# A feed-forward / linear-attention / feed-forward block: where GpSimd's outer product starts beside the vector engine's work

**Trace summary.** The page is one execution under the profiler, slowest core; times in us unless marked ns, Lnnn a source line. Parts: engine busy times, 40 slices in busy tenths (PEclk is TensorE's granted clock), DMA queues, the critical chain, the costliest instruction groups (busy, mean ns, idle before and its releaser), DMA issues.

```text
span 692.6 us, 11415 instructions
## 1 busy us (share of the span) xinstructions
PE 488.1 (70%) x2877; PEld 382.2 (55%) x2877; DVE 494.4 (71%) x1598; ACT 246.8 (36%) x713; POOL 485.8 (70%) x465
## 2 busy tenths in 40 slices
PE   3938708993997869787767798896289849989100
PEld 3736608882986446454643454566189839977000
DVE  6893816772787598898989979997767627633952
ACT  3314004670665413222421332333056616653000
POOL 3077877777777776664778666687777777777774
PEclk9975867996998798886757978995589969999655
DMA  6998118975996000000120000001189759941332
GB/s 192 304 314 260 42 53 227 271 224 145 248 263 166 7 5 19 23 16 16 46 53 9 0 16 23 24 27 51 52 243 256 229 152 258 266 138 50 96 96 63
DMA packets 125871, 85.61 MB, mean 124 GB/s; under 512 B 10270, under 2 KB 117186, under 8 KB 125826
## 3 DMA queue, kind: packets, MB, share of 16 engines
q1 hardware_dynamic: 71938, 39.45, 19.7%
q0 software_dynamic: 12288, 25.19, 13.0%
q10 hardware_dynamic: 41600, 20.45, 10.5%
HBM read 39.70 MB, written 45.35 MB: 123 GB/s over the span
## 4 chain that ended last, share of the span: by engine, by line
PE 29%; DVE 27%; POOL 22%; issue 12%; DVEq 3%; DMA 3%; ACT 2%; POOLq 0%; ACTq 0%
POOL y_tok L478 13%; POOL xs_rows L465 8%; PE bank L906 6%; PE bank L928 5%; PE bank L893 4%; DVE num_den L1375 3%; DVE hot_slots L1370 3%; PE bank L886 3%; DVEq L1240 2%; PE bank L743 2%; DVE x L1290 2%; DVE xsT L1256 1%; PE bank L970 1%; PE bank L812 1%; DVE top_id L1147 1%
## 5 line engine op out<-in xcount | busy, mean ns | idle before, releaser
L465 POOL DMA_INDIRECT xs_rows<-xn,slots x192 | 193.3, 1007 | 85.4 <-issue 55.7
L478 POOL DMA_INDIRECT y_tok<-ys_rows,slots x192 | 189.1, 985 | 56.8 <-issue 55.6
L645 ACT ACTIVATE hT<-bank,w_ring 128x128 f32<-128x128 f32 x312 | 91.8, 365 | 130.0 <-PE bank L906 126.8
L1250 DVE COPY w_ring<-experts 128x257 f32 x312 | 87.6, 323 | 38.2 <-issue 22.5
L489 POOL TENSOR_TENSOR w_ring<-qk,v_aug 128x1152 f32<-128x1152 f32 x32 | 70.8, 2214 | 54.4 <-ACT qk L564 54.1
L906 PE MATMUL bank<-xsT,w_ring 128*128 128x128 f32 x624 | 93.4, 288 | 8.8 <-DVE xsT L1256 8.7
L1256 DVE COPY xsT<-bank 128x384 f32<-128x384 f32 x104 | 57.2, 550 | 54.8 <-PE bank L886 54.2
L886 PE MATMUL bank<-ident,xs_in 128*128 128x128 f32 x312 | 54.4, 289 | 51.4 <-DMA xs_in<-xs_rows 39.1
L906 PEld LDWEIGHTS bank<-xsT,w_ring 128*128 128x128 f32 x624 | 81.8, 200 | 14.9 <-DVE xsT L1256 14.6
L893 PE MATMUL bank<-w_ring,hT 128*128 128x128 f32 x624 | 87.2, 276 | 1.2 <-ACT hT L645 1.2
L928 PE MATMUL bank<-w_ring,tri 128*128 128x360 f32 (+1 forms) x192 | 81.9, 571 | 3.2 <-POOL w_ring L489 1.8
(11 more groups left out here) (157 smaller groups left out, 763.8 us busy)
## 6 DMA issues: line engine op xcount, KB each, us to landing
xs_in<-xs_rows SPq DMA_DIRECT2D x104, 192.0 KB
ys_rows<-ys_out ACTq DMA_DIRECT2D x104, 192.0 KB
xs_rows<-ys_out SPq DMA_DIRECT2D x2, 4992.0 KB, 26.3
xs_rows<-xn,slots POOLq DMA_INDIRECT x192
y_tok<-ys_rows,slots POOLq DMA_INDIRECT x192, 2.5
out_dram<-x SPq DMA_DIRECT2D x7, 256.0 KB, 2.4
x<-in_L_attn_x_dram SPq DMA_DIRECT2D x2, 512.0 KB, 4.4
out_dram<-x SPq DMA_DIRECT2D x4, 64.0 KB, 1.6
```

The lines of the kernel that those rows point to most:

```text
L465: pool.indirect_dma_start(xs_rows[g], bass.IndirectOffsetOnAxis(slots[:, n, k:k + 1], 0), xn[:, n, :], None).then_inc(xs_scattered[g], 16)
L478: pool.indirect_dma_start(y_tok[:, g * GT + t, k, :], None, ys_rows[g], bass.IndirectOffsetOnAxis(slots[:, g * GT + t, k:k + 1], 0)).then_ ...
L645: ins = act.activation(hT[:, C % 2, u * P:(u + 1) * P], bank[2 + C % 2][:, u * P:(u + 1) * P], ACT.Gelu, bias=w_ring[:, C % RING, u, 2 * F ...
L1250: ins = dve.tensor_copy(w_ring[:, C % RING, u:u + 1, :], experts[:, bass.ds(e, 1), :])
```

**Old kernel.**

- time, median of 3 runs: 695.97 us (690.63 to 699.05)
- profiled execution: 694.37 us, span 692.6 us
- busy share PE / DVE / ACT / POOL: 70% / 71% / 36% / 70%
- granted TensorE clock, mean: 0.812
- chain that ended last, by engine: PE 29%, DVE 27%, POOL 22%, issue 12%
- attention, first group's tiles, 226 to 335 us: granted clock: 0.82
- attention, second group's tiles, 365 to 466 us: granted clock: 0.85

**Reference program.**

```python
x = x + 0.5 * ffn(layernorm(x))          # shared + 3 of 31 experts + residual
x = x + attn(layernorm(x))
x = x + 0.5 * ffn(layernorm(x))

def attn(x):                              # 16 heads of 8
    q, k, v = heads(x @ qkv_w.T + qkv_b)
    q, k = relu(q) + 1e-6, relu(k) + 1e-6
    kv  = cumsum(einsum('bhld,bhle->bhlde', k, v), axis=2)
    den = maximum(einsum('bhld,bhld->bhl', q, cumsum(k, axis=2)), 1e-6)
    out = einsum('bhld,bhlde->bhle', q, kv) / den[..., None]
    return merge(out) @ out_w.T + out_b
```

**Patch.** The outer product of a tile that isn't the first of its group also waits until the vector engine has done the first of its three products of the preceding tile. On the vector engine, the small operations of gap 1 move from ahead of the reduce over features to behind it, beside those of gap 2.

```diff
@@ outer(n), GpSimd
                 if n >= 2:
                     pool.wait_ge(sums_done, CUTS * (n - 1))
+                if n % GT:
+                    pool.wait_ge(sums_read, CUTS * (n - 1) + 1)
@@ apply(t), vector engine
                                           ).then_inc(sums_read, 1)
-                    gap(t, 1)
                     dve.wait_ge(sums_read, CUTS * (n + 1))
                     summed = mark(dve.tensor_reduce(num_den[:], weighed[:], AXX, ALU.add))
+                    gap(t, 1)
                     gap(t, 2)
                     dve.wait_ge(dve_step, summed)
```

**Estimate beforehand.** TensorE's tile work, about 5 us a tile at full clock, was taken to set the pace while the vector engine keeps up. Savings of 13 and 6 us less 2 us gave -17 us: 679 us, range 665 to 696.

**Outcome.** The edit saved 3.9% of the run time.

The changed kernel takes 667.74 us (median of 4 runs, 666.85 to 668.65) against 695.29 us before: a ratio of 0.9609, 95% interval 0.9582 to 0.9636. It is 27.6 us faster, in the forecast direction and within its range, but by 10.6 us more than the 17 us that were summed.

What follows compares the result with a forecast made beforehand.

Steps and rivals of the forecast that it cites:

- the 17 us that were summed: Whole kernel: 13 us from TensorE's waits plus 6 us from its slow clock, less 2 us of costs elsewhere.
- Small operations are held for as long as the outer product runs: Vector engine, quad tiles of the attention stage: held time of 2.7 + 1.4 us a tile should mostly go.
- The small operations then meet an idle GpSimd: Attention tiles: with the outer product beside two products and the reduce, small vector-engine operations find GpSimd idle; no separate size.
- The 2 us that the prediction set against scatters and additions together: Attention stage: a 2 us cost for later scatters and for GpSimd's additions, which now fall on the small operations.
- one half-sentence: Vector engine in the attention tiles: the first gap's small operations no longer delay the reduce; no separate size.
- Half of TensorE's 27.3 us of waits goes, 13 us, less 2 us for costs elsewhere: Attention tiles: TensorE's waits for the state (19.6 us) and attn_o (7.7 us) halve, since real vector work still exceeds 5 us.
- Half of about five slow-clock stretches at 2.5 us each, 6 us: TensorE behind its waits in the attention tiles: half the stretches at lowered clock go, saving 6 us.
- The scatters pass the gain on to the end: After the last outer product: the scatters that follow it carry the -17 us through to the kernel's end.
- The other side, the loop of outer product, sums and first product becoming the pace: 32 attention tiles: GpSimd starts late, adding 0.5 us each, giving 712 us; slower by over 2% had chance 0.07.

**Why the prediction was right in direction and too small.**

The main cause of the 27.6 us: GpSimd's outer product (2.17 us a tile) holds small SBUF operations of the vector engine until it ends, so that TensorE waits for the vector engine and then runs at a slow clock, and the change moves the outer product beside operations that it doesn't hold. With the outer product cut to 2 of its 16 heads (0.43 us), the kernel before fell from 695.4 to 654.2 us with no change of order, and the same change then gained 3.4 us instead of 27.6.

- *Small operations are held for as long as the outer product runs.* Right. A 4-column add of 2.85 us took 0.16 us after the change, the three products and the 1.35 us reduce kept their durations beside the outer product, and the vector engine's busy time in the tiles fell by 20.6 us for the same instructions. The Trainium skill's "SBUF — State Buffer", section "Who interferes with whom", has the same division: a vector instruction with two SBUF inputs contends with a GpSimd instruction that reads SBUF, one with at most one SBUF input outside the two-port modes does not, and a reduce never does. The trace agrees for the add (2.85 us beside an outer product, 0.16 us free), the products from PSUM and the reduce. A 4-column multiply with one SBUF input was held too (1.56 us in the kernel before); whether it ran in a two-port mode no run here shows.
- *The small operations then meet an idle GpSimd.* This step failed in part. GpSimd's two additions hold them as well (1.01 and 1.12 us in a quad tile, one in which the vector engine also works out layer-norm statistics), and the 16-column guard of the attention's denominator took 13.8 us in the tiles after the change and 6.2 us before. The 2 us that the prediction set against scatters and additions together were too little.
- *Both parts of the change are needed.* The prediction gave the moved gap one half-sentence. The wait alone gave 15.2 us and the moved gap alone nothing (+2.4 us); the gap is worth 12.4 us behind the wait, since its operations otherwise stand between the products and the reduce, under the outer product, and delay the reduce (by 2.6 us in a quad tile).
- *Half of TensorE's 27.3 us of waits goes, 13 us, less 2 us for costs elsewhere.* The net of 11 us was near what happened, 12.2 us less idle time of TensorE in the tiles, but by luck: both parts were too small. The waits for the vector engine (its state and attn_o) fell from 28.0 to 6.3 us, by 21.7 us and not 13. Even with no change of order, the short outer product left only 10.4 us of them, so the vector engine's real work was a lower floor than the half that I left standing. New waits for the outer product took 14 us back (1.8 to 15.8 us), of which the prediction had nothing.
- *Half of about five slow-clock stretches at 2.5 us each, 6 us.* This is the term that was mis-sized: TensorE's busy time in the tiles fell by 15.1 us (164.1 to 149.0), and those 9 us more are most of the 10.6 us by which the sum fell short. The granted clock rose from 0.82 and 0.84 in the two groups to 0.93 and 0.96 of 2.4 GHz. Not five but seven stretches of some 5 us ran at 0.50 to 0.67 behind waits, and five of them went, not half; the two that are left (0.62 and 0.54) follow new waits for the outer product, of 1.84 and 1.14 us. The faster clock pays in full only with the holds gone. With extra matmuls filling the waits and the holds left in place, the clock in the tiles was 0.96 and 0.95, and the time fell by just 6.5 us (693.9 to 687.4), since TensorE then waited for the vector engine instead; that this is near the 6 us forecast is chance. The Trainium skill's "TensorE: Matmul & The Clock Gate", section "HAM oscillation — how this bites in real kernels", tells of waits that let the clock fall so that the next work starts slow; the trace agrees, with 0.50 in the 5.1 us behind a wait of 5.08 us and 1.00 in a stretch whose wait was filled.
- *The scatters pass the gain on to the end.* Right: from the last outer product to the end took 231.9 us before and 232.1 us after.
- *The other side, the loop of outer product, sums and first product becoming the pace.* It didn't happen. The steps fell from 6.56 to 5.64 us a tile. TensorE's 18 waits for the outer product are where it shows.

What stays open: how the remaining 12 us between the changed kernel's tiles (169.4 us) and those of the kernel before with a short outer product (157.2 us) divide between operations still held by GpSimd's additions and the outer product's own length on TensorE's path.

**What to carry to other kernels.**

Where GpSimd and the vector engine run side by side, look for tiny operations with durations far above their median, ending as a GpSimd operation ends; then time the GpSimd operation to lie beside what it doesn't hold (here products that read PSUM, and a reduce), and move everything that it holds behind that. Do both: delaying it without clearing the space, or clearing the space without delaying it, gave 15.2 us and nothing, where together they gave 27.6. TensorE, when it waited for a held vector engine, paid again as its clock fell (0.50 in the 5.1 us behind a wait of 5.08 us), so judge a wait by the slow stretch behind it too. By itself that part was worth less than the busy time suggests: with the waits filled and the holds left, TensorE's own work took some 19 us less (164.1 to 144.7) and the kernel 6.5 us less.

**What the runs showed of the hardware that I had not expected.**

Operations with one SBUF input are held too, as the 4-column multiply of 1.56 us in the kernel before already was. A 128x4 tensor_scalar lasted 1.57 us beside an outer product when the wait was added alone, and in the changed kernel the 128x16 guard of the denominator, 0.17 us in the median, lasted up to 1.69 us. One operation can be held through two GpSimd operations in a row, as in this stretch of the changed kernel's timeline:

```profile
261.27 2.18 POOL L491 TENSOR_TENSOR w_ring<-qk,v_aug 128x1152 f32<-128x1152 f32 x1
...
262.88 1.60 DVE L1389 TENSOR_SCALAR den<-num_den 128x16 f32<-128x16 f32 x1
263.40 1.04 POOL L506 TENSOR_TENSOR y_tok<-y_tok,half_gate 128x512 f32<-128x512 f32 x1
```

The guard starts under the outer product, isn't let in when that ends at 263.45, and ends at 264.48, just after the addition's end at 264.44. Over 30 tiles the guard took 13.8 us after the change and 6.2 us before: part of the held time didn't go but moved.

A hold can also begin before the GpSimd operation's recorded start. In the kernel before, the add of 2.85 us began 0.64 us ahead of its outer product, beside a gather:

```profile
274.79 0.95 POOL L478 DMA_INDIRECT y_tok<-ys_rows,slots  x1 [0.30 <-issue]
275.04 0.17 DVE L1036 TENSOR_TENSOR quad_a<-quad_stats 128x4 f32<-128x4 f32 x1
```

The 4-column operation just ahead of it, beside the same gather, took 0.17 us, so a gather alone doesn't hold. Why the add was held ahead of the outer product's recorded start stays open; what the change saved on it, 2.69 us, is more than the outer product's 2.17 us.
